# First norm of a transformer layer: VectorE issues the coefficients right behind the statistics and copies the transposed tile one tile later in its own order

## The diff under test

On VectorE the coefficients of tile t follow its statistics at once; the copy of the transposed tile is that of t-1 in round t (before: t-2), the eviction of V that of t-2 (before: t-3), and `rope_mul` and `norm_max` move one round up with them. ScalarE's eviction of V moves one round up too. The second load of the V weights waits for one normed tile, that of Q for three (before: two), that of K for five (before: four). `norm_stats` and `norm_coeffs` are as they were.

```diff
     def gpsimd_program(e):
         e.dma_start(out=wvo[:, 0:4096], in_=d_wv[0]).then_inc(s_wv[0], 16)
+        e.wait_ge(s_xn, 1)
         e.dma_start(out=wvo[:, 4096:8192], in_=d_wv[1]).then_inc(s_wv[1], 16)
-        e.wait_ge(s_xn, 2)
+        e.wait_ge(s_xn, 3)
         e.dma_start(out=wqs[:, :], in_=d_wq).then_inc(s_wq, 16)
-        e.wait_ge(s_xn, 4)
+        e.wait_ge(s_xn, 5)
         e.dma_start(out=wks[:, :], in_=d_wk).then_inc(s_wk, 16)
...
     # vector_program
-        for t in range(NTT + 4):
+        for t in range(NTT + 3):
             if t < NTT:
                 e.wait_ge(s_x[t % 4], 16 * (t // 4 + 1))
                 if t >= 3:
                     e.wait_ge(s_xn, t - 2)
                 norm_stats(xt[t % 4][:, 0:512], xt[t % 4][:, 512:1024], t).then_inc(s_mv, 1)
-            if 2 <= t <= NTT + 1:
-                v = t - 2
+                norm_coeffs(0, t)
+            if 1 <= t <= NTT:
+                v = t - 1
                 e.wait_ge(s_tr, v + 1)
                 e.tensor_copy(xnT[...v * 128:(v + 1) * 128], psb[v % 2]...).then_inc(s_xnT, 1)
-            if t < NTT:
-                norm_coeffs(0, t)
-            if 3 <= t <= NTT + 2:
-                v = t - 3
+            if 2 <= t <= NTT + 1:
+                v = t - 2
                 e.wait_ge(s_v, 2 * v + 2)
                 e.tensor_copy(V4[:, v, 4:8, 0:128], ps[2 + (2 * v + 1) % 3]...).then_inc(s_vd, 1)
+            if t >= 5 and (t - 5) % 4 == 0:
+                rope_mul((t - 5) // 2)
+                rope_mul((t - 5) // 2 + 1)
             if t >= 6 and (t - 6) % 4 == 0:
-                rope_mul((t - 6) // 2)
-                rope_mul((t - 6) // 2 + 1)
-            if t >= 7 and (t - 7) % 4 == 0:
-                norm_max((t - 7) // 2)
-                norm_max((t - 7) // 2 + 1)
+                norm_max((t - 6) // 2)
+                norm_max((t - 6) // 2 + 1)
...
     # scalar_program
-        for t in range(NTT + 3):
+        for t in range(NTT + 2):
             if t < NTT:
                 std(0, t)
                 if t >= 4:
                     e.wait_ge(s_tr, t - 3)
                 apply(xn[t % 4][:, :], xt[t % 4][:, :], 0, t, s_xn)
-            if 3 <= t:
-                v = t - 3
+            if 2 <= t:
+                v = t - 2
                 e.wait_ge(s_v, 2 * v + 1)
                 e.activation(V4[:, v, 0:4, 0:128], ps[2 + (2 * v) % 3]..., AF.Copy).then_inc(s_va, 1)
```

## The computation

```python
def _layernorm(x, eps=1e-5):
    m, v = mean(x), var(x)                     # over the 1024 features
    return (x - m) / sqrt(v + eps)

def attn(x, w_aq, w_ak, w_av, w_ao):           # 8 heads of 128
    q = rope(einsum('btm,mhd->bthd', x, w_aq))
    k = rope(einsum('btm,mhd->bthd', x, w_ak))
    v = einsum('btm,mhd->bthd', x, w_av)
    s = einsum('bihd,bjhd->bhij', q, k) / 128 - 1e30 * causal_mask
    return einsum('bihd,hdm->bim', einsum('bhij,bjhd->bihd', softmax(s), v), w_ao)

# x: (8, 2048, 1024) float32
x = x + attn(_layernorm(x), w_aq, w_ak, w_av, w_ao)
x = x + ffn(_layernorm(x), ...)                # one shared and 8 routed experts, top 2
```

## Where the time went without the edit

| | before |
|---|---|
| time, median of 3 runs | 1921.21 us |
| the profiled execution's own time | 1890.91 us |
| its span, slowest core (core 3) | 1889.1 us |
| spans of the 8 cores | 1854.8 to 1889.1 us |
| PE busy | 1695.5 us (90%) |
| DVE busy | 566.4 us (30%) |
| ACT busy | 488.4 us (26%) |
| DMA busy share, slices of 3.5 us, 3.5 to 56 us | 0.8 or more |

### Its profile

The page is one execution under the profiler, slowest core; times in us unless marked ns, Lnnn a source line. Parts: engine busy times, 40 slices in busy tenths (PEclk is TensorE's granted clock), DMA queues, the critical chain, the costliest instruction groups (busy, mean ns, idle before and its releaser), DMA issues.

```text
span 1889.1 us, 29773 instructions; the slowest of 8 cores (1854.8 to 1889.1 us)
## 1 busy us (share of the span) xinstructions
PE 1695.5 (90%) x9802; PEld 835.8 (44%) x9802; DVE 566.4 (30%) x1335; ACT 488.4 (26%) x785; POOL 757.3 (40%) x736
## 2 busy tenths in 40 slices
PE   3768999998989799999999998989989898999997
PEld 1334555554444344444444444444444343444443
DVE  3454555554731332222222111112212121222221
ACT  2225776776431111111111111111111111111111
POOL 0013544450000023201555555556556565566660
PEclk9889999999989899999999999999999899999999
DMA  9412894009829222327989689995989849772121
GB/s 190 139 45 45 112 112 46 2 11 339 292 79 178 51 34 30 40 34 117 159 152 164 101 133 158 145 167 82 160 137 189 141 78 171 138 129 35 25 28 30
DMA packets 98313, 208.58 MB, mean 110 GB/s; under 512 B 70510, under 2 KB 70638, under 8 KB 89984
## 3 DMA queue, kind: packets, MB, share of 16 engines
q0 software_dynamic: 80896, 171.75, 54.9%
q1 hardware_dynamic: 17280, 34.93, 6.4%
HBM read 2024.89 MB, written 54.07 MB: 1101 GB/s over the span
## 4 chain that ended last, share of the span: by engine, by line
PE 51%; DMA 15%; issue 7%; DVE 2%; ACT 2%; another core or an unknown queue 2%; POOL 1%; POOLq 0%; DVEq 0%; ACTq 0%; SPq 0%
PE ps L673 15%; PE ps L694 15%; PE ps L698 13%; DMA W<-gu,ring 9%; DMA out<-yb 3%; DMA W<-dn,ring 2%; PE ps L642 2%; PE ps L582 2%; PE ps L632 1%; ACT hb L1145 1%; PE ps L543 1%; PE ps L449 1%; PE ps L526 0%; DVE hT L1033 0%
## 5 line engine op out<-in xcount | busy, mean ns | idle before, releaser
L694 PE MATMUL ps<-W,xTb 128*128 (+1 forms) x1760 | 433.9, 391 | 56.3 <-issue 34.8
L1047 DVE TENSOR_TENSOR hb<-hb,ps 128x512 bf16<-128x512 bf16 x220 | 151.3, 688 | 1014.8 <-ACT hb L1145 513.1
L698 PE MATMUL ps<-W,xTb 128*128 (+1 forms) x1760 | 425.8, 386 | 0.0
L673 PE MATMUL ps<-W,hT 128*128 (+1 forms) x1760 | 401.5, 381 | 4.1 <-DMA W<-dn,ring 4.1
L423 POOL DMA_INDIRECT W<-gu,ring x304 | 303.1, 997 | 219.2 <-PE ps L698 88.1
L1145 ACT ACTIVATE hb<-ps 128x512 bf16<-128x512 f32 x220 | 131.4, 597 | 741.9 <-PE ps L642 527.5
L694 PEld LDWEIGHTS ps<-W,xTb 128*128 128x128 bf16 x1760 | 171.0, 100 | 250.2 <-issue 81.1
L698 PEld LDWEIGHTS ps<-W,xTb 128*128 128x128 bf16 x1760 | 175.7, 100 | 219.4 <-issue 20.7
L673 PEld LDWEIGHTS ps<-W,hT 128*128 128x128 bf16 x1760 | 168.7, 98 | 188.1 <-issue 9.3
L433 POOL DMA_INDIRECT W<-dn,ring x152 | 151.3, 996 | 148.1 <-PE ps L673 119.0
L1108 ACT ACTIVATE pT<-ps,negm 128x512 bf16<-128x512 f32 (+1 forms) x288 | 183.2, 666 | 80.7 <-PE ps L526 47.7
(11 more groups left out here) (167 smaller groups left out, 1270.5 us busy)
## 6 DMA issues: line engine op xcount, KB each, us to landing
xt<-x SPq DMA_DIRECT2D x16, 512.0 KB, 14.4
xw<-x SPq DMA_DIRECT2D x16, 512.0 KB, 6.4
sgu<-gu POOLq DMA_DIRECT2D x2, 4096.0 KB, 54.7
W<-sgu POOLq DMA_DIRECT2D x4, 2048.0 KB, 17.2
out<-x SPq DMA_DIRECT2D x16, 512.0 KB, 8.4
out<-yb POOLq DMA_DIRECT2D x16, 512.0 KB
W<-gu POOLq DMA_DIRECT2D x4, 2048.0 KB, 35.7
W<-gu,ring POOLq DMA_INDIRECT x304
```

Of the source, the lines that this page charges most:

```text
L673: mm = e.matmul(ps[5 + half][:, :], hT[c % 3][:, q * 128:(q + 1) * 128], wslice(32768 + c * 4096 + q * 1024 + half * 512, 512), start=c == ...
L694: mm = e.matmul(ps[(c % 2) * 2][:, :], xT[:, kc * 128:(kc + 1) * 128], wslice(c * 8192 + kc * 1024, 512), start=kc == 0, stop=kc == 7)
L698: mm = e.matmul(ps[(c % 2) * 2 + 1][:, :], xT[:, kc * 128:(kc + 1) * 128], wslice(c * 8192 + kc * 1024 + 512, 512), start=kc == 0, stop=kc ...
L1047: e.tensor_mul(hb[:, :], hb[:, :], ps[(c % 2) * 2 + 1][:, :]).then_inc(s_h, 1)
```

## Forecast, written ahead of the run

Loads were taken to bound the first stage up to about 60 us, then TensorE and its waits on VectorE. From 1910 us, 14 us (longer chain) plus 3 us (K's weights) gave 1927 us, range 1902 to 1950.

## Timing with the edit

Run time went up by 1.1%.

The changed kernel takes 1917.83 us (median of 19 runs, 1904.54 to 2085.55), the kernel before 1903.54 us (median of 19 runs on the same chips, 1885.02 to 2062.43). The ratio is 1.0107, 95% interval 1.0077 to 1.0138: 1.1% slower, about 20 us. In some runs one die of the chip is disturbed and slower; the ratios leave such runs out, the medians do not.

The account below looks back on a forecast made before the run.

Parts of the forecast that it names:

- the longer chain: First stage, behind `rope_mul` and `norm_max`: statistics to V takes 4.77 us, 2.4 more, twice a cycle, three cycles: 14 us.
- K's weights: Start of the first stage: their load, issued one tile later, lands about 3 us after 55.45 us; 3 us lost.
- The clock: TensorE's granted clock: more idle time ahead of TensorE could lower it; given no term, only room in the range.
- The head start: First tiles: TensorE some 8 us ahead, as V of tile 0 skips tile 2's statistics; nothing left after K's weights.
- The strongest way to the other side: First stage: K's weights no later, the 8 us ahead kept, statistics slip into VectorE's idle time; 1907 us.

## Afterwards

### Why the prediction was right in direction and size, and which terms were off

**The main cause, outright.** TensorE transposes tile t and then multiplies tile t-1, and twice in a cycle of four tiles VectorE stands in work that waits for TensorE (`rope_mul` for the rotary products, `norm_max` for the squared norms). Before, VectorE had computed the statistics of the next tile ahead of that, and TensorE transposed it meanwhile. The change moved copies, evictions, `rope_mul` and `norm_max` one round up but left the statistics in their round, so the statistics of that tile came to stand behind them, and TensorE stood until they, the square root, the coefficients and the norm's application were through. With the statistics of those six tiles put ahead again, and all else as changed, the kernel took 1890.7 us instead of 1917.8, a ratio of 0.9937 (0.9908 to 0.9967) to the kernel before, and the stretch of three cycles of four tiles, from the first rotary product to the fourth, fell from 106.8 us (88.6 in the kernel before) to 78.0, mean of the 8 cores.

**Direction and total: as forecast.** The forecast was 17 us or 0.9% slower; measured were 1.07% (0.77 to 1.38), about 20 us. The forecast time, 1927 us, is 9 above the 1917.8 measured, since it started from 1910 us for the kernel before, whose median is 1903.5 over 19 runs. That the total comes so near is in part luck: of its two terms, 14 us for the longer chain was 4 too small (18.2) and 3 us for K's weights was 2 too large (0.7); the two errors have different causes and offset each other in part.

**The longer chain behind `rope_mul` and `norm_max`: the mechanism held, its size was off.** The forecast took 4.77 us from the statistics to V instead of 2.38 (the way to the transpose and the transpose, read from tile 1 at the start), six times: 14 us. Measured were 4.61 us instead of 2.38 and 2.37, and in all 18.2 us, mean of the 8 cores. Two things were missed.
- The sixth place is not like the other five. Before, the statistics of the last tile were done ahead of the last `norm_max`, and V started 0.74 us behind the copy (140.47 to 141.21 us). After, it starts 4.61 us behind the statistics (157.36 to 161.97). That one place cost 3.9 us, not 2.4; with 5 x 2.23 for the others it makes 15 of this core's 17.9 us.
- The clock. The forecast left it to the range, and it makes most of the rest. On core 3 TensorE's idle time grew by 13.0 us over three cycles, and the granted clock fell from 0.88 to 0.81; the same products took 71.11 us instead of 66.19, 4.9 us more, part of which lies in the transposes counted above (1.03 us instead of 0.61 each). Its two levels, 1.2 and 2.4 GHz, are to be seen in V itself: behind a wait of 5.98 us 16 products took 6.20 us, at a granted clock of 0.50 from 76 to 80 us; without a wait they took 3.62. The Trainium skill, "TensorE: Matmul & The Clock Gate", section "What's actually happening", says that the throttled clock is the default and that activity releases it; this trace agrees, since the slow products are those behind an idle stretch.

**K's weights: this step failed.** The forecast had TensorE standing before K's weights in the kernel before, and so took a landing 3 us later as 3 us lost. In the mean of the 8 cores the load was issued 3.5 us later (31.5 to 35.1) and landed 5.0 us later (54.2 to 59.2), so the delay itself was there and larger. What was wrong is the wait that was to be lengthened: only core 3, the one that was read, waited for K's weights before (2.70 us); on the other seven TensorE was held by a tile whose x came late (5.5 to 9.2 us), and the first use of K's weights came at 60.4 us, 6 us behind the landing. After, all eight wait for them, 9.8 to 11.4 us, and the first use is at 59.3 us. The eight products behind this wait take 3.25 to 3.60 us instead of 1.89, and at the first rotary product the changed kernel is 0.7 us behind, not 3. With the old waits put back into the changed kernel the weights landed at 56.1 us and the stage ended 2.6 us sooner, but the ratio, 1.0093 (1.0051 to 1.0136), is not told apart from 1.0107; with the new waits alone in the kernel before, the stage ended 3.1 us later in the one trace. So two comparisons of single traces put the new waits at about 3 us at the end of the stage; in the changed kernel they were paid from the head start of the first tiles.

**The head start: used up, as forecast.** V of tile 0 started at 19.12 us instead of 26.40 on core 3, and nothing of it was left at the first rotary product. Another order of the loads moves their traffic and does not remove it: the busy share of the DMA engines in the first 60 us is 0.97 to 0.98 on the 8 cores before and 0.90 to 0.98 after. The Trainium skill, "DMA: Bandwidth & Descriptors", section "Issuing engines are not separate DMA queues", says that transfers issued by different engines share the same 16 DMA engines and interleave. This trace agrees: with the weight loads of GpSimd held back, x came earlier by SyncE's loads (the statistics of the fifth tile start at 31.80 us instead of 39.71 on core 3) and K's weights 5.0 us later.

**The strongest way to the other side** (K's weights no later whatever the order of the loads, the 8 us ahead kept, and the statistics slipping into VectorE's idle time: 1907 us) did not come true. K's weights landed later, the head start went into the wait for them, and VectorE's order is fixed, so the statistics couldn't slip anywhere: VectorE was idle 6.09 us ahead of the `norm_max` at 118.47 us, with the statistics of the next tile waiting behind it in its list.

**Not tried:** the statistics put ahead at one of the six places alone, and put ahead together with the old waits of the loads. No run holds the clock fixed, so the split of the 18.2 us into waits and slower products is read from traces (cores 3 and 5) and not from a run.

### What to carry to other kernels

When an engine's list is moved by a round, look not at what moves but at what changes sides with the instructions that wait for the other engine: work put ahead of such an instruction is hidden in its wait, work behind it is added to the chain. Here six short statistics on the wrong side cost 18 us, and on the right side, with the copies one round up, they gave 0.6% over the kernel before. And read a wait on all cores before it is made a term of a sum: core 3 waited for K's weights, seven cores waited for a tile, and a landing 5.0 us later moved the mean first use by -1.1 us.

### What the runs showed of the hardware

- The first use of K's weights differed by up to 7.8 us between the cores of one run (55.5 to 63.3 us before), although all cores run the same program and the weights had landed within 2.4 us of each other (53.0 to 55.4); the stretch bound by engines differed by 2.0 us (88.0 to 90.1).
- A wait of TensorE costs more than its length: with 13.0 us more idle time went 4.9 us more busy time for the same products, as the granted clock of the stretch fell from 0.88 to 0.81 (core 3). With the statistics ahead, the idle time was 7.4 us less than before, the clock 0.91 and the busy time 2.8 us less.
